# Two small clips of an expert gate, written to PSUM instead of SBUF

### Which function is being tuned?

```python
xe = jnp.einsum('ti,eir->ter', x, Vg)
proj = jnp.einsum('ter,eir->tei', xe, Vg)
residuals = jnp.linalg.norm(x[:, None, :] - proj, axis=-1)      # 8 per token
rw = jax.nn.softmax(-residuals, axis=1)
mask = (rw > 1 / 8) & topk_mask                                  # top 2
fw = rw * mask
sw = fw.sum(axis=1, keepdims=True)
sw = jnp.where(sw == 0, jnp.ones_like(sw), sw)
w = fw / sw
final = jnp.einsum('te,teo->to', w, jnp.einsum('ti,eoi->teo', x, We) + be[None])
```

### What was edited?

The clip of the sums of squares wrote back over them in SBUF; it now writes to 32 free columns of the gate's PSUM bank, where the logarithm reads it (the logarithm's own output stays in SBUF). The clip of the kept sums wrote four columns of SBUF; it now writes four free columns of the same bank, where the reciprocal reads them. Both clips still read SBUF. No instruction is added or removed, and the order on every engine and the semaphores stay.

```diff
     def act_g_gate(self, b):
-        ss, sp = self.gate_room()[0:2]
+        ss, sp, limited = [self.gate_room()[i] for i in (0, 1, 7)]
         yield
         act.wait_ge(self.v_g_a.sem, self.v_g_a.at(b))
-        act.activation(ss, ss, ACT.Ln).then_inc(self.a_g_norm.sem)
+        act.activation(ss, limited, ACT.Ln).then_inc(self.a_g_norm.sem)
...
     def gate_room(self):
         sb, ps = self.gate, self.banks[4]
-        return by_e(sb, 0), by_e(ps, 0), by_e(sb, 32), by_e(ps, 32), by_e(ps, 64), by_e(sb, 96), by_e(ps, 128)
+        return by_e(sb, 0), by_e(ps, 0), by_e(sb, 32), by_e(ps, 32), by_e(ps, 64), by_e(sb, 96), by_e(ps, 128), by_e(ps, 96), ps[:, 160:160 + NT]
...
     def dve_g_gate(self, b, general):
-        dve.tensor_scalar(ss, ss, LN_MIN, None, ALU.max).then_inc(self.v_g_a.sem)
+        dve.tensor_scalar(limited, ss, LN_MIN, None, ALU.max).then_inc(self.v_g_a.sem)
...
-        dve.tensor_scalar(col(4), kept, KEPT_MIN, None, ALU.max).then_inc(c.sem)
+        dve.tensor_scalar(total, kept, KEPT_MIN, None, ALU.max).then_inc(c.sem)
         yield
         dve.wait_ge(c.sem, c.at(b, 10))
-        dve.reciprocal(col(5), col(4)).then_inc(c.sem)
+        dve.reciprocal(col(5), total).then_inc(c.sem)
```

More of the change, by code:

```diff
@@ L865, in gate_room @@
         by_e = lambda at, i: at[:, i:i + NT * NE].rearrange("p (k e) -> p k e", k=NT)
-        return by_e(sb, 0), by_e(ps, 0), by_e(sb, 32), by_e(ps, 32), by_e(ps, 64), by_e(sb, 96), by_e(ps, 128)
+        return by_e(sb, 0), by_e(ps, 0), by_e(sb, 32), by_e(ps, 32), by_e(ps, 64), by_e(sb, 96), by_e(ps, 128), by_e(ps, 96), ps[:, 160:160 + NT]
     def dve_g_gate(self, b, general):
         dve, gb = self.dve, self.gate
-        ss, sp, rw, rwp, rank, fw, kp = self.gate_room()
+        ss, sp, rw, rwp, rank, fw, kp, limited, total = self.gate_room()
         w9 = gb[:, 128:164].rearrange("p (k e) -> p k e", k=NT)
```

### What did one profiled run look like?

One profiled execution on the slowest core, in us unless ns is written; L12 is line 12 of the kernel. 1 busy time (PEld: TensorE's weight loads), 2 busy tenths in 40 slices (PEclk: granted clock), 3 DMA queues, 4 the chain that ended last, 5 costly groups with the idle time before them and its releaser, 6 DMA issues.

```text
span 1626.3 us, 23772 instructions
## 1 busy us (share of the span) xinstructions
PE 1481.4 (91%) x7687; PEld 795.5 (49%) x7687; DVE 1397.2 (86%) x2518; ACT 1242.2 (76%) x2144; POOL 1235.5 (76%) x1219
## 2 busy tenths in 40 slices
PE   5356899999999999999999999999998899999997
PEld 2122344444444444444444444434444678788876
DVE  5999899999999999999999999998432688988763
ACT  6776799998989899898989989896655455455542
POOL 5988899898989889898989889898233345555552
PEclk8577799999999999999999999999999799999999
DMA  4000000000000000000000000000200000000000
GB/s 155 0 0 1 20 3 19 12 9 21 1 20 3 18 11 11 20 1 20 1 21 7 14 20 1 20 3 19 92 11 11 1 1 14 14 14 14 14 14 29
DMA packets 14688, 27.59 MB, mean 17 GB/s; under 512 B 3981, under 2 KB 4566, under 8 KB 14042
## 3 DMA queue, kind: packets, MB, share of 16 engines
q1 hardware_dynamic: 14554, 25.98, 5.7%
HBM read 9.20 MB, written 4.19 MB: 8 GB/s over the span
## 4 chain that ended last, share of the span: by engine, by line
PE 36%; POOL 24%; issue 17%; DVE 15%; ACT 7%; DMA 1%; SPq 0%; POOLq 0%; ACTq 0%; DVEq 0%
POOL sum_fast L719 9%; PE bank L1146 6%; PE bank L1639 6%; PE bank L1615 6%; DVE state_fast L695 5%; POOL prob_fast L1194 4%; PE bank L1215 3%; PE bank L808 3%; POOL sum_fast L713 2%; PE bank L1659 2%; PE bank L1588 1%; ACT prob_fast L1162 1%; PE bank L1593 1%; POOL g_prod_fast L966 1%; DVE gate_fast L859 1%
## 5 line engine op out<-in xcount | busy, mean ns | idle before, releaser
L695 DVE TENSOR_TENSOR_SCAN state_fast<-state_fast,bank 128x512 f32<-128x512 f32 x512 | 590.3, 1198 | 2.7 <-ACT bank L662 1.9
L719 POOL TENSOR_TENSOR sum_fast<-sum_fast,state_fast 128x512 f32<-128x512 f32 x384 | 481.0, 1278 | 23.4 <-DVE state_fast L695 23.4
L1162 ACT ACTIVATE prob_fast<-bank 128x1024 f32<-128x1024 f32 x320 | 325.2, 1019 | 86.1 <-PE bank L1146 63.0
L1146 PE MATMUL bank<-stacks_fast 64*128 64x512 f32 (+3 forms) x2048 | 360.8, 462 | 18.0 <-ACT prob_fast L1162 8.4
L680 ACT ACTIVATE state_fast<-chan_all_kept,neg_a_fast 128x512 f32<-128x512 f32 x512 | 341.9, 715 | 2.5 <-POOL sum_fast L713 2.1
L1146 PEld LDWEIGHTS bank<-stacks_fast 64*128 64x128 f32 x2048 | 171.9, 186 | 223.6 <-ACT prob_fast L1162 113.2
L1194 POOL TENSOR_SCALAR_AFFINE_SELECT prob_fast<-prob_fast 128x512 f32<-128x512 f32 x256 | 169.5, 676 | 131.9 <-ACT prob_fast L1162 131.8
L1215 PE MATMUL bank<-prob_fast,v_ext_fast 128*32 128x512 f32 (+3 forms) x2048 | 178.7, 461 | 2.5 <-POOL prob_fast L1194 2.4
L1828 POOL TENSOR_TENSOR cell_a_fast<-th_fast,cell_a_fast 128x512 fp32r<-128x512 f32 x64 | 90.6, 1417 | 117.4 <-ACT cell_a_fast L1700 117.2
L808 PE MATMUL bank<-we_t_fast,xnt_g_fast 128*128 128x512 f32 x256 | 139.2, 639 | 3.6 <-DVE own_fast L953 2.1
L775 PE MATMUL bank<-resid_m_fast,xnt_g_fast 128*128 128x512 f32 x256 | 130.6, 629 | 7.5 <-DVE gate_fast L859 4.9
(11 more groups left out here) (218 smaller groups left out, 2666.6 us busy)
## 6 DMA issues: line engine op xcount, KB each, us to landing
stacks_fast<-parts_fast SPq DMA_DIRECT2D x128, 64.0 KB
stacks_fast<-rest_fast SPq DMA_DIRECT2D x128, 32.0 KB
out_x<-f_out_fast SPq DMA_DIRECT2D x16, 256.0 KB, 2.0
x_res_kept<-in_x SPq DMA_DIRECT2D x1, 2048.0 KB, 13.9
chan_all_kept<-in_h_t SPq DMA_DIRECT2D x2, 1024.0 KB, 9.3
x_res_kept<-in_x SPq DMA_DIRECT2D x1, 1024.0 KB, 9.5
chan_all_kept<-in_w_t SPq DMA_DIRECT2D x3, 256.0 KB, 3.0
x_res_kept<-in_x SPq DMA_DIRECT2D x2, 256.0 KB, 2.9
```

The source lines that it names most:

```text
L695: dve.tensor_tensor_scan(h[:], h[:], self.banks[0][:], 0.0, ALU.mult, ALU.add).then_inc(self.v_scan.sem)
L719: pool.tensor_tensor(part[:], part[:], self.state(b, i + 1)[:], ALU.add).then_inc(self.p_sum.sem)
L1146: ins = pe.matmul(self.scores(b, step)[:, c:c + SEQ - P * kt], rows[:, 1, h // 2, P * kt:P * kt + P], rows[:, 0, h // 2, P * kt:SEQ], star ...
L1162: act.activation(self.probs[u % 2][:, i * 1024:(i + 1) * 1024], self.scores(b, 5 * g + n)[:], ACT.Exp, scale=SCALE).then_inc(self.a_prob.sem)
```

### How long did it take before?

| | before |
|---|---|
| median of 3 runs | 1627.31 us (1626.37 to 1628.66) |
| the profiled execution, its own time | 1627.94 us |
| its span in the profile | 1626.3 us |
| mean granted clock of TensorE | 0.95 |
| TensorE matmul busy | 1481.4 us (91%) |
| VectorE busy | 1397.2 us (86%) |
| ScalarE busy | 1242.2 us (76%) |
| GpSimd busy | 1235.5 us (76%) |

### What happened to the run time?

The edit saved 2.2% of the run time.

| | before | after |
|---|---|---|
| median of 4 runs | 1626.84 us (1626.14 to 1628.66) | 1592.43 us (1589.60 to 1597.06) |
| ratio to before, 95% interval | | 0.9784 (0.9771 to 0.9798) |
| span of the profiled execution | 1626.3 us | 1589.5 us |
| mean granted clock of TensorE | 0.950 | 0.964 |
| VectorE busy | 1397.2 us | 1357.1 us |

What follows compares the result with a forecast made beforehand. VectorE was taken to bound the first phase. Removing 2.68 and 0.77 us per sequence would give 55 us over 16 sequences; about 2.3 us for each of 15, 35 us, was expected, hence 1592 us, range 1577 to 1612.

Steps and rivals of the forecast that it cites:

- The mechanism of the stall: At both clips: SBUF-to-SBUF clips wait for GpSimd to pause on a shared SBUF path; medians 2830 and 934 ns.
- The rival that the SBUF input alone makes a clip wait: At the new clips: stalls stay, PSUM accesses add some ten ns, 1628 us; chance of within 0.2% was 0.07.
- VectorE bounds the first phase: In the first phase's steady stretch: VectorE sets the pace, busy 282.88 of 290 us, ahead of TensorE with 277.68.
- The terms of the sum: Per sequence: 2.68 us off the first clip, 0.77 off the second; 55 us for 16, 35 expected to come through.
- TensorE's idle time as a cap: In the steady stretch: TensorE idles only 12.3 of 290 us, 3.1 a sequence, capping the gain near 50 us.
- New, smaller waits take their place: In the engines' order, planned round the stalls: new, smaller waits replace them and reduce the gain; no separate size given.

### Why the prediction hit the time, and which step failed

**Main cause.** The gain of 34.4 us (1626.8 to 1592.4) is the end of one stall, that of the first clip, in front of the logarithm. As a TENSOR_SCALAR from SBUF to SBUF it waited for a pause of GpSimd, 2830 ns in the median where 182 are enough, and it did so at a place where ScalarE, next in its order with the logarithm, could do nothing else. With the first clip alone in PSUM the kernel took 1595.0 us, the same as the whole change within the interval; with the second alone 1626.3 us against 1628.4.

**The mechanism of the stall: right.** The prediction read the stall as a wait for a path to SBUF that VectorE and GpSimd share, and expected that a PSUM output would be enough to avoid it. Eleven long stalls ended 0.03 to 0.05 us behind the end of a GpSimd run; with PSUM at the output none was left. The runs show the wait for GpSimd; the path itself is the reading that fits, and no run isolates it. Writing to other SBUF cells changed nothing (1628.3 us). The same cells in a two-input form, with a PSUM tile as the other input, took the stall away just as well (178 ns, 1594.1 us). The rival that the SBUF input alone makes a clip wait is refuted by the change itself, which still reads SBUF. What the prediction left out is that the wait need not last until GpSimd pauses: with the first clip alone in PSUM, twelve of the sixteen second clips, still from SBUF to SBUF, got in between two GpSimd adds after 0.23 to 0.29 us.

**"VectorE bounds the first phase": this step failed.** It was read from the busy shares (282.88 of 290 us), and a stall was priced by the time it took VectorE. When the second clip's stall was taken away, some 0.7 us of VectorE's time for each sequence, the kernel gained 2 us in all, and VectorE's waits for TensorE grew by 7.3 us over eight sequences. And the same 2.6 us of extra VectorE work for each sequence in the changed kernel cost 44 us ahead of the first clip, 40 behind it, 28 ahead of the second clip and 66 behind the experts' last sum. VectorE was idle for 2.2 us a sequence in that kernel, and that its work then no longer fits explains only some 7 us of each, by an estimate. The reading that fits them all is a loop through in-order engines: a VectorE delay costs what it makes ScalarE, TensorE and GpSimd stand idle. For the first clip it was shown directly, as a delay of the same length without the stall brought the loss back; for the other places it is read from the waits. In the kernel before, ScalarE stood 21.0 us over eight sequences at the logarithm (2.6 each), GpSimd's masks waited 35.6 us for ScalarE (16.8 after), and TensorE's value projection 17.7 us (none after). Round a stalled clip, such as the one from 603.28 to 606.12 us in the trace of the kernel before, there was a mutual hold: the clip waited for GpSimd to pause, GpSimd paused only when it lacked ScalarE's next exponentials, and ScalarE waited for the clip.

**The terms of the sum: their total was right, their shares were not.** Per sequence, 2.68 us were put on the first clip and 0.77 on the second, 55 us in all, of which 35 were to come through, 2.3 us for each of 15 sequences. In fact the steady interval fell by 3.2 us (71.76 to 68.55), more than the 2.68 of the first clip, but only eleven sequences had stalled, not fifteen; the second clip's term, 0.77, was worth 2 us in all when it was taken away alone. The two errors of size, too small a gain for each sequence and too many sequences (2.3 x 15 against 3.2 x 11), cancelled, so that the forecast of 1592 us came so close is in part luck. The count could have been read beforehand: stalled clips can be counted in its trace, and the interval that began with the last clip before the stalls was 68.65 us already in the kernel before.

**TensorE's idle time as a cap: this step failed too.** The cap of 3.1 us for each sequence took TensorE's busy time as fixed. But the sequence became 3.2 us shorter, and TensorE's busy time fell from 277.68/290 x 71.76 = 68.7 to 283.31/290 x 68.55 = 67.0 us for each sequence, with the same matmuls. The clock has a part in this. Granted clock round the stall in the kernel before (third to last column; busy TensorE is the first number after the length):

```profile
603.00:606.20 3.20, 2.55 (x18) 0.85 (x16) 3.20 (x3) 0.56 (x2) 3.09 (x4) 1.00 0.09 31
606.20:609.00 2.80, 1.23 (x6) 1.26 (x7) 2.77 (x6) 2.77 (x7) 0.00 (x0) 0.79 0.09 29
609.00:612.00 3.00, 3.00 (x30) 1.46 (x31) 2.64 (x10) 2.61 (x5) 2.77 (x3) 0.62 0.22 49
```

and at the same place in the changed kernel:

```profile
589.00:592.00 3.00, 3.00 (x21) 1.20 (x20) 2.97 (x7) 2.90 (x8) 3.00 (x4) 1.00 0.13 48
592.00:595.00 3.00, 2.36 (x34) 1.37 (x34) 2.93 (x12) 3.00 (x5) 2.42 (x4) 1.00 0.25 64
```

Before, ScalarE was busy 0.56 of 3.2 us during the stall; TensorE then ran dry, 1.23 busy of 2.8 us, and its granted clock fell to a mean of 0.79 and then 0.62, between the full 2.4 GHz and the lower 1.2 GHz. After, it stayed at 1.00. All kernels in which ScalarE was held by 2 us and more a sequence show 0.97 or 0.98 from 380 to 960 us, all others 1.00. That this is what lifts the gain of a sequence from 2.7 to 3.2 us fits the size but was not isolated.

**"New, smaller waits take their place": right, and small.** In the changed kernel VectorE waits 8.6 us over about eight sequences for TensorE ahead of the attention's residual sum, where it had waited 2.8. TensorE's score matmuls wait 6.3 us, nine times, for the transfer that brings their input, a wait that they did not have before; TensorE, with 283.3 of 290 us, is now the busiest.

### What carries over to other kernels?

A tiny VectorE instruction whose median is many times its minimum can be a stall inside the busy time: compare its end with the ends of GpSimd's runs, and look for a TENSOR_SCALAR with both ends in SBUF (a RECIPROCAL and a TENSOR_REDUCE with both ends there did not stall); its output in PSUM, or a two-input form with one of them in PSUM, took the stall away here. Price a stall by the place, not by the engine's busy share: what other in-order engines stand still for it is what comes back, and a stall that none of them feels (here the second clip's) gives next to nothing. Count the stalled instances and compare intervals with and without a stall in the trace before; that gave the gain per sequence without a model.

### What did the runs show of the hardware?

- A waiting clip is not always served when the running GpSimd instruction ends: in the kernel before, one that started at 603.28 was passed by one more add and two masks, and ended at 606.12, when GpSimd had nothing left at 606.09. The stall of 2.8 us is that of 32 numbers per partition; what was left of GpSimd's run set its length.
- It can slip in at a boundary: a clip that started at 247.50 ended at 247.83 between an add and a mask, and with the first clip alone in PSUM, twelve of sixteen second clips ended in 0.23 to 0.29 us between two adds. These had started 0.2 to 0.3 us ahead of the boundary; the clip at 603.28 had 0.4 us to its first one and was passed. Why one gets in and another does not was not settled.
- Not every instruction with one SBUF input and an SBUF output stalls: under a busy GpSimd, RECIPROCAL over 4 numbers took 178 ns at most, and TENSOR_REDUCE over 576 numbers 754 ns at most, 744 in the median.
- Reading 32 numbers from PSUM went with a shorter logarithm on ScalarE: 198 ns in the median against 229.
- 2.6 us of added work on one engine cost between 1.8 and 4.1 us for each of the 16 sequences (28 to 66 us), by its place in the order.
